# Gated graph layers on one core: rows normalized in place of their partial sums, and the second relu fused into the add of x

**Profile.** One profiled execution on the slowest core, in us unless ns is written; L12 is line 12 of the kernel. 1 busy time (PEld: TensorE's weight loads), 2 busy tenths in 40 slices (PEclk: granted clock), 3 DMA queues, 4 the chain that ended last, 5 costly groups with the idle time before them and its releaser, 6 DMA issues.

```text
span 1049.6 us, 10108 instructions
## 1 busy us (share of the span) xinstructions
PE 963.1 (92%) x4420; PEld 316.4 (30%) x4420; DVE 163.5 (16%) x244; ACT 115.8 (11%) x187; POOL 52.2 (5%) x67
## 2 busy tenths in 40 slices
PE   5777989999999999999999999999999999987932
PEld 1112323333333333333333333333333333322310
DVE  0000100200111110101111110102201012254553
ACT  1001100200100110011000110001200001232320
POOL 2000000000000000000000000000000000023333
PEclk9999999999999999999999999999999999998955
DMA  9999999999999999999799999999879999998000
GB/s 365 417 416 421 420 421 421 421 421 421 420 421 419 421 420 380 421 421 420 305 406 423 420 401 349 399 411 421 352 299 404 416 421 421 422 421 342 13 18 30
DMA packets 56908, 393.08 MB, mean 374 GB/s; under 512 B 6400, under 2 KB 8736, under 8 KB 9760
## 3 DMA queue, kind: packets, MB, share of 16 engines
q1 hardware_dynamic: 55440, 388.26, 90.0%
q0 software_dynamic: 1424, 4.17, 1.1%
HBM read 390.31 MB, written 2.10 MB: 374 GB/s over the span
## 4 chain that ended last, share of the span: by engine, by line
PE 75%; DMA 17%; DVE 3%; POOL 2%; issue 1%; SPq 1%; ACT 1%; POOLq 0%; DVEq 0%; ACTq 0%
PE shared_acc L556 36%; PE open_acc L547 17%; DMA ring<-adj_t 12%; PE nh_acc L547 4%; PE ni_acc L547 4%; PE r_acc L547 3%; PE z_acc L547 3%; PE shared_acc L547 2%; DMA held<-adj_t 2%; DMA out<-summed 2%; PE z_acc L634 2%; PE ni_acc L628 1%; POOL stats L518 1%; PE r_acc L625 1%; POOL summed L522 1%
## 5 line engine op out<-in xcount | busy, mean ns | idle before, releaser
L556 PE MATMUL shared_acc<-ring,xr 128*64 128x512 f32 x896 | 390.2, 592 | 2.0 <-DMA ring<-adj_t 2.0
L556 PE MATMUL shared_acc<-ring,hr 128*64 128x512 f32 x896 | 390.3, 593 | 0.0
L547 PE MATMUL open_acc<-ring,xr 128*64 128x512 f32 x896 | 208.9, 609 | 31.3 <-DMA ring<-adj_t 29.2
L556 PEld LDWEIGHTS shared_acc<-ring,xr 128*64 128x64 f32 x896 | 122.1, 137 | 253.8 <-issue 253.2
L556 PEld LDWEIGHTS shared_acc<-ring,hr 128*64 128x64 f32 x896 | 122.1, 137 | 0.0
L547 PEld LDWEIGHTS open_acc<-ring,xr 128*64 128x64 f32 x896 | 63.8, 139 | 169.9 <-issue 125.7
L547 PE MATMUL open_acc<-held,xr 128*64 128x512 f32 x256 | 58.0, 596 | 4.9 <-DMA held<-adj_t 4.9
L547 PE MATMUL open_acc<-ring,hr 128*64 128x512 f32 x224 | 50.4, 594 | 0.0
L547 PE MATMUL z_acc<-ring,hr 128*64 128x512 f32 x176 | 45.2, 592 | 0.0
L547 PE MATMUL r_acc<-ring,hr 128*64 128x512 f32 x176 | 45.2, 592 | 0.0
L399 DVE TENSOR_TENSOR gate_in<-open_acc,gate_in 64x512 f32<-64x512 f32 x16 | 10.2, 678 | 212.2 <-ACT gate_in L305 212.2
(11 more groups left out here) (84 smaller groups left out, 525.7 us busy)
## 6 DMA issues: line engine op xcount, KB each, us to landing
ring<-adj_t SPq DMA_DIRECT2D x336, 1024.0 KB, 16.2
held<-adj_t SPq DMA_DIRECT2D x32, 1024.0 KB, 17.7
xr<-x_rows SPq DMA_DIRECT2D x8, 256.0 KB, 20.9
x_keep<-x_pack POOLq DMA_DIRECT2D x8, 256.0 KB, 6.5
out<-summed POOLq DMA_DIRECT2D x7, 256.0 KB, 2.6
out<-summed SPq DMA_DIRECT2D x1, 256.0 KB, 2.2
squared<-wih_t POOLq DMA_DIRECT2D x2, 48.0 KB, 7.2
w_gate<-whh_t POOLq DMA_DIRECT2D x2, 48.0 KB, 7.0
```

The source lines that it names most:

```text
L547: done = pe.matmul(acc[h][own(t), :], rows_of[:, b.chunk, TQ * k + t, :], tile_of(b, k, t, h), start=first, stop=last)
L556: done = pe.matmul(shared_acc[h][own(z), :], rows_of[:, b.chunk, TQ * k + t, :], tile_of(b, k, t, h), start=first, stop=last)
```

**Timings so far.**

| | before |
|---|---|
| median of 3 runs | 1052.54 us (1050.76 to 1052.6) |
| time of the profiled execution | 1051.45 us |
| its span | 1049.6 us |
| TensorE (PE) busy | 963.1 us, 92% |
| VectorE (DVE) busy | 163.5 us, 16% |
| ScalarE (ACT) busy | 115.8 us, 11% |
| GpSimd (POOL) busy | 52.2 us, 5% |
| HBM read | 390.31 MB |
| mean granted clock of TensorE | 0.972 |

**Reference program.**

```python
def _ggc(x, adj, W, wih, whh, bih, bhh):
    m = adj @ (x @ W)
    gi = m @ wih.T + bih
    gh = x @ whh.T + bhh
    i_r, i_z, i_n = jnp.split(gi, 3, axis=-1)
    h_r, h_z, h_n = jnp.split(gh, 3, axis=-1)
    r = jax.nn.sigmoid(i_r + h_r)
    z = jax.nn.sigmoid(i_z + h_z)
    n = jnp.tanh(i_n + r * h_n)
    return (1.0 - z) * n + z * x

h = jax.nn.relu(_ggc(x, adj, W1, wih1, whh1, bih1, bhh1))
y = x + jax.nn.relu(_ggc(h, adj, W2, wih2, whh2, bih2, bhh2))
return (y - mean(y)) / sqrt(var(y) + 1e-5)        # over each row of 64
```

**Change tried.**

`summed` and `squared` are no buffers of their own any more: a row of the second layer is summed, centered and scaled in its own slice of `part`, and its squares go into its own slice of `xr`. `stats` has a set of its own for each row. The wait of the add on the store of the row before is gone. The relu of the second layer moves from ScalarE into VectorE's add of x (a maximum with 0, then the add), the last step of the mix writes `fresh` directly, and the turn waits for that step. The turn writes its columns in the order of the rows, so that readers of the bank go through it in straight order. The weights loaded at the start lie in `part` instead of `summed` and `squared`. The order of the blocks and of the steps is as before.

```diff
-        w_mid = summed[0:D, 0:2, :]
-        wih = squared[0:D, 0:6, :].rearrange("i (l a) d -> i l (a d)", l=2)
+        w_mid = part[0:D, NB - 1, 0:2 * D].rearrange("i (l d) -> i l d", l=2)
+        wih = part[0:D, NB - 2, 0:6 * D].rearrange("i (l o) -> i l o", l=2)
...
+        def summed(row):
+            return part[:, row.q, :].rearrange("p (t d) -> p t d", d=D)
+        def squared(row):
+            return xr[:, row.q, :, :]
...
             def relus(row):
                 act.wait_ge(new_ready, row.index + 1)
-                if row.index > NB:
-                    act.wait_ge(h_turned, row.index)
-                target = fresh[:, :] if row.layer else h_keep[:, row.q, :]
-                act.activation(target, work[:, :], ACT.Relu).then_inc(h_ready, 1)
+                act.activation(h_keep[:, row.q, :], work[:, :], ACT.Relu).then_inc(h_ready, 1)
...
-                if step == RELU:
+                if step == RELU and what.layer == 0:
...
             def pre_tanh(row):
-                if row.index:
+                if 0 < row.index <= NB:
                     dve.wait_ge(h_ready, row.index)
...
             def mix(row):
-                dve.tensor_tensor(work[:, :], work[:, :], new[:, :], ALU.add).then_inc(new_ready, 1)
+                if row.index > NB:
+                    dve.wait_ge(h_turned, row.index)
+                dve.tensor_tensor((fresh if row.layer else work)[:, :], work[:, :], new[:, :], ALU.add).then_inc(new_ready, 1)
 
             def norm(row):
                 n = row.index - NB
                 dve.wait_ge(h_turned, row.index + 1)
-                if n:
-                    dve.wait_ge(stored[0], 16 * n)
-                dve.tensor_tensor(summed[:, :, :].rearrange("p (h j) d -> p h j d", h=2), by_half(turned_bank(row)),
-                                  xr[:, row.q, :, :].rearrange("p (h j) d -> p h j d", h=2), ALU.add).then_inc(h_taken, 1)
+                dve.scalar_tensor_tensor(out=summed(row), in0=by_row(turned_bank(row)), scalar=0.0, in1=xr[:, row.q, :, :],
+                                         op0=ALU.max, op1=ALU.add).then_inc(h_taken, 1)
...
             def turn(row):
-                pe.wait_ge(h_ready, row.index + 1)
                 if row.layer:
+                    pe.wait_ge(new_ready, row.index + 1)
                     pe.wait_ge(z_gate_ready, row.index + 1)
+                else:
+                    pe.wait_ge(h_ready, row.index + 1)
...
-                bank = turned_bank(row)
+                turned = turned_bank(row)[:, :].rearrange("p (h j d) -> p h j d", h=2, d=D)
                 for j in range(JH):
-                    done = pe.transpose(bank[:, j * P:(j + 1) * P], source[:, j, :], ident[:, :])
+                    done = pe.transpose(turned[:, :, j, :], source[:, j, :], ident[:, :])
```

More of the change, by code:

```diff
@@ L170, in gated_graph_layers @@
         fresh = sb("fresh", [P, HALF])
-        summed = sb("summed", [P, KT, D])
-        squared = sb("squared", [P, KT, D])
-        stats = sb("stats", [P, 4, KT])
+        stats = sb("stats", [P, NB, 4, KT])
         minus_half = sb("minus_half", [P, KT])
@@ L244, in turned_bank, with by_row @@
             return z_acc if row.layer else ni_acc
-        def by_half(bank):
-            return bank[:, :].rearrange("p (j h d) -> p h j d", h=2, d=D)
+        def summed(row):
+            return part[:, row.q, :].rearrange("p (t d) -> p t d", d=D)
+        def squared(row):
+            return xr[:, row.q, :, :]
+        def by_row(bank):
+            return bank[:, :].rearrange("p (t d) -> p t d", d=D)
         def spread(column):
@@ L283, in _ @@
             sp.dma_start(out[last.q].rearrange("h p e -> p h e"),
-                         summed[:, :, :].rearrange("p (h j) d -> p h (j d)", h=2)).then_inc(stored[1], 16)
+                         summed(last).rearrange("p (h j) d -> p h (j d)", h=2)).then_inc(stored[1], 16)
             sp.wait_ge(stored[0], 16 * (NB - 1))
@@ L339, in relus @@
                 act.wait_ge(new_ready, row.index + 1)
-                if row.index > NB:
-                    act.wait_ge(h_turned, row.index)
-                target = fresh[:, :] if row.layer else h_keep[:, row.q, :]
-                act.activation(target, work[:, :], ACT.Relu).then_inc(h_ready, 1)
+                act.activation(h_keep[:, row.q, :], work[:, :], ACT.Relu).then_inc(h_ready, 1)
             def keep_rows(row):
                 act.wait_ge(h_turned, row.index + 1)
-                act.activation(hr[:, row.q, :, :].rearrange("p (h j) d -> p h j d", h=2), by_half(turned_bank(row)),
-                               ACT.Copy).then_inc(hr_ready, 1)
+                act.activation(hr[:, row.q, :, :], by_row(turned_bank(row)), ACT.Copy).then_inc(hr_ready, 1)
             for at, n, step, what in steps:
@@ L439, in norm @@
                 dve.wait_ge(h_turned, row.index + 1)
-                if n:
-                    dve.wait_ge(stored[0], 16 * n)
-                dve.tensor_tensor(summed[:, :, :].rearrange("p (h j) d -> p h j d", h=2), by_half(turned_bank(row)),
-                                  xr[:, row.q, :, :].rearrange("p (h j) d -> p h j d", h=2), ALU.add).then_inc(h_taken, 1)
+                dve.scalar_tensor_tensor(out=summed(row), in0=by_row(turned_bank(row)), scalar=0.0, in1=xr[:, row.q, :, :],
+                                         op0=ALU.max, op1=ALU.add).then_inc(h_taken, 1)
                 dve.wait_ge(h_taken, n + 1)
-                dve.tensor_reduce(stats[:, 0, :], summed[:, :, :], AX.X, ALU.add).then_inc(mean_ready, 1)
+                dve.tensor_reduce(stats[:, n, 0, :], summed(row), AX.X, ALU.add).then_inc(mean_ready, 1)
             def scale(row):
@@ L450, in scale @@
                     dve.wait_ge(mean_ready, n + 1)
-                    then_next(dve.tensor_scalar(stats[:, 1, :], stats[:, 0, :], 1.0 / D, None, ALU.mult))
-                    then_next(dve.tensor_tensor(summed[:, :, :], summed[:, :, :], spread(stats[:, 1, :]), ALU.subtract))
-                    then_next(dve.tensor_tensor(squared[:, :, :], summed[:, :, :], summed[:, :, :], ALU.mult))
+                    then_next(dve.tensor_scalar(stats[:, n, 1, :], stats[:, n, 0, :], 1.0 / D, None, ALU.mult))
+                    then_next(dve.tensor_tensor(summed(row), summed(row), spread(stats[:, n, 1, :]), ALU.subtract))
+                    then_next(dve.tensor_tensor(squared(row), summed(row), summed(row), ALU.mult))
                 else:
                     dve.wait_ge(squares_ready, n + 1)
-                then_next(dve.tensor_reduce(stats[:, 2, :], squared[:, :, :], AX.X, ALU.add))
-                dve.tensor_scalar(stats[:, 3, :], stats[:, 2, :], 1.0 / D, EPS, ALU.mult, ALU.add).then_inc(var_ready, 1)
+                then_next(dve.tensor_reduce(stats[:, n, 2, :], squared(row), AX.X, ALU.add))
+                dve.tensor_scalar(stats[:, n, 3, :], stats[:, n, 2, :], 1.0 / D, EPS, ALU.mult, ALU.add).then_inc(var_ready, 1)
                 if row is rows[-1]:
                     dve.wait_ge(root_ready, n + 1)
-                    dve.tensor_tensor(summed[:, :, :], summed[:, :, :], spread(stats[:, 0, :]), ALU.mult).then_inc(norm_ready, 1)
+                    dve.tensor_tensor(summed(row), summed(row), spread(stats[:, n, 0, :]), ALU.mult).then_inc(norm_ready, 1)
             for at, n, step, what in steps:
@@ L510, in center @@
                 pool.wait_ge(mean_ready, n + 1)
-                then_next(pool.tensor_scalar(stats[:, 1, :], stats[:, 0, :], 1.0 / D, None, ALU.mult))
-                then_next(pool.tensor_tensor(summed[:, :, :], summed[:, :, :], spread(stats[:, 1, :]), ALU.subtract))
-                pool.tensor_tensor(squared[:, :, :], summed[:, :, :], summed[:, :, :], ALU.mult).then_inc(squares_ready, 1)
+                then_next(pool.tensor_scalar(stats[:, n, 1, :], stats[:, n, 0, :], 1.0 / D, None, ALU.mult))
+                then_next(pool.tensor_tensor(summed(row), summed(row), spread(stats[:, n, 1, :]), ALU.subtract))
+                pool.tensor_tensor(squared(row), summed(row), summed(row), ALU.mult).then_inc(squares_ready, 1)
             def scale(row):
@@ L517, in scale @@
                 pool.wait_ge(var_ready, n + 1)
-                pool.tensor_tensor(stats[:, 0, :], stats[:, 3, :], minus_half[:, :], ALU.pow).then_inc(root_ready, 1)
+                pool.tensor_tensor(stats[:, n, 0, :], stats[:, n, 3, :], minus_half[:, :], ALU.pow).then_inc(root_ready, 1)
                 if row is rows[-1]:
@@ L521, in scale @@
                 pool.wait_ge(root_ready, n + 1)
-                pool.tensor_tensor(summed[:, :, :], summed[:, :, :], spread(stats[:, 0, :]), ALU.mult).then_inc(norm_ready, 1)
+                pool.tensor_tensor(summed(row), summed(row), spread(stats[:, n, 0, :]), ALU.mult).then_inc(norm_ready, 1)
                 pool.wait_ge(norm_ready, n + 1)
                 pool.dma_start(out[row.q].rearrange("h p e -> p h e"),
```

(2 more changed lines are left out.)

**Effect.** The edit saved 2.6% of the run time.

| | before | changed |
|---|---|---|
| median | 1052.0 us (1050.76 to 1052.6, 4 runs) | 1024.18 us (1023.63 to 1025.68, 4 runs) |
| profiled execution, its span | 1051.45 us, 1049.6 us | 1023.63 us, 1021.8 us |
| TensorE, VectorE, ScalarE, GpSimd busy | 963.1, 163.5, 115.8, 52.2 us | 957.2, 164.1, 110.7, 52.1 us |
| mean granted clock of TensorE | 0.972 | 0.987 |

The ratio of the changed kernel to the kernel before is 0.9739, with a 95% interval of 0.9722 to 0.9756. It is 27.8 us faster; 1027 us had been forecast.

What follows compares the result with a forecast made beforehand. Up to about 940 us TensorE and the adj stream bound it, then closing the second layer's rows with a store in the loop. 13, about 3, 4.8 and 4.8 us sum to 25.6 us: 1027 us, range 1022 to 1032.5 us.

Steps and rivals of the forecast that it cites:

- Blocks still running: While blocks still run: earlier z matmuls near 944 and 965.49 us and fewer relu waits, 13 us at the last block.
- the first term: While blocks still run: the z matmuls near 944 us come about 2.8 us earlier.
- The stream doesn't take it back: Stream of adj: last loads land near 967 us, some 6 us before TensorE would want them.
- The sixth row: Its gates don't wait for an add, about 3 us more, so its turn comes some 16 us earlier.
- The cycle of the last rows: Turn to turn falls from 12.9 to about 10.5 us, z at half clock; two cycles give 4.8 us.
- The last add: Last row's add waits until 1040.53 us for a store though its turn ended at 1035.7 us; gives 4.8 us.
- GpSimd's scaling of a row: In the last rows, GpSimd's scaling of one row still fits inside the next row's cycle.
- The relu: Relu waits ahead of turns give 1 to 1.5 us; the last rows' cycle also runs without the relu.
- The way to slower: Split transpose writes or two-operation add beside GpSimd's work cost more than waits give, ending near 1056 us; slower 0.02.

**Why the prediction was right, and which terms were mis-sized.**

**The main cause.** The change made the kernel 27.8 us faster because VectorE's add of x into a row no longer waits for the store of the row before. Before, every row used one buffer. The add waited 40.0 us in all for stores. The z matmuls of the next row share a bank with the transposed row and waited for the add, 15.1 us in all. On ScalarE the tanh stands behind z's sigmoid, so the tanh and the mix waited too. With that one wait put back into the changed kernel it took 1052.21 us, ratio to the kernel before 1.0001 (0.9992 to 1.0011). With the wait put back for the last three rows alone it took 1035.3 us, 11.1 us over the changed kernel.

**Blocks still running, 13 us forecast.** The prediction named the z matmuls at 944 us (2.8 us), those at 965 us (6.5 us), 2.4 us of matmuls at half clock after that idle time, and 1 to 1.5 us of waits for the relu. The r matmuls of the sixth row, behind the last block, came 13.38 us earlier, 0.36 of which were there before the stage began. Term by term: from the first row's gates to the third's z, 2.83 us, which holds 0.67 us of relu; to the fourth's z, 7.21 us, which holds 0.64 us of relu; to the fifth row's r (979.85 to 967.13 us) another 2.32 us of clock; and 0.66 us of relu at the turn before the sixth. So the 2.8 us of the first term came out only with a wait for the relu in them; the relu's waits are 2.0 us in all. The idle time of 6.50 us, after which the clock was at half, is gone. TensorE's granted clock between 960 and 980 us was 0.83 before (0.50, that is 1.2 GHz, from 964 to 970 us) and is 1.00 now. The Trainium skill, "TensorE: Matmul & The Clock Gate", section "What's actually happening", says that a monitor of TensorE's activity passes either half or all of the pulses of a 2.4 GHz clock. The trace agrees: z took 1.98 us after the idle time and takes 1.08 us without it.

**The stream doesn't take it back.** This step held, with less to spare than it said. The last load of adj is issued at 949.0 us in the changed kernel and lands 18.5 us later, at 967.5 us; before, it was issued at 952.2 us and landed 16.3 us later. TensorE comes to this quarter about 1.7 us after 970.0 us, where it came to it 1.7 us after 982.7 us. So some 4 us are left where about 6 us had been forecast.

**The sixth row, about 3 us more and its turn some 16 us earlier.** Its z matmuls gained 2.26 us more and its turn 1.06 us more, 3.3 us together, which makes 16.70 us.

**The cycle of the last rows: the term that was mis-sized.** The prediction took about 10.5 us from turn to turn, with z at half clock, and so 4.8 us for two cycles. The sum comes to that when r and n are taken at half clock too, as the first of the last two cycles before had them. The cycles measured 9.31 and 9.32 us, and gave 7.2 us. In the kernel before, TensorE stood idle between n and z until the add was done (1.75 and 2.57 us), and z too ran at half clock (1.98 us). In the second of these cycles the clock had come back for n, as this line of the timeline before shows, and z was slow again at 1028.35 us, after the idle time:

```profile
1025.18 0.59 PE L628 MATMUL ni_acc<-gate_in,w_gate 64*64 64x512 f32 x1
```

Now r, n and z follow each other without a gap; r begins at half clock (1.97 and 1.89 us), the clock is back by the end of n, and z runs at full clock (1.08 us). With turn, r, n and z all at half clock, as in the first of the cycles before, z would end 6.9 us after its turn begins (1.06 + 1.90 + 2.0 + 1.98 us); in the trace it ends 5.2 and 5.4 us after. Taking the wait out from between n and z shortened z too, as it had with the z at 965 us, where the prediction did count it. How much of z runs at half clock is not the same after every such idle time: with the wait put back for the last three rows alone z took 1.97 us after 2.91 us of idle time and 1.33 us after 2.50 us.

**The last add, 4.8 us.** The forecast was that the last row's add of x would save another 4.8 us, its own wait for a store. It came 4.80 us earlier than its turn alone would bring it (28.68 less 23.88 us).

**What the sum left out.** The prediction had GpSimd's scaling of a row fit inside the next row's cycle, and it does, but GpSimd's work then runs beside steps of VectorE that it had not met before. From the last add to the end took 9.07 us before and takes 9.95 us now. The small multiplication of VectorE for the last row's mean (L453) took 1.03 us where it had taken 0.17. It now starts just behind a 128x512 operation of GpSimd, which the old kernel had finished by then. Inside the cycles the first step of the mix took 1.23 and 1.01 us instead of 0.69, again beside GpSimd. So the cycles gained 1.7 and 1.5 us by the clock and gave back 0.5 and 0.3 us. With the 7.2 us in place of 4.8 and 0.9 us given back at the end, and the other terms at 16.7 and 4.8 us, the sum is 27.8 us, where 25.6 us had been forecast. The forecast came this near partly by luck, as its misses have different signs: 2.4 us too little for the cycles and 0.7 us too little up to the sixth row's turn (0.36 us of which is no part of the change), against 0.9 us that it did not take off at the end.

**The relu.** The prediction put it inside both the early waits and the cycle, and did not say that it counts only with the store gone. With the relu back on ScalarE and no wait on stores the kernel took 1027.78 us, 3.6 us over the changed one, and with the old order of the columns besides 1026.59 us, 2.4 us over it. That is what is left of two effects: with the relu back the turn comes later, but the first step of the mix no longer meets GpSimd's operation and takes 0.69 us. With the relu moved and the wait in place nothing was gained (1052.21 us). While the store was in the loop, the path from the mix went through the variance, the scaling and the store to the add, and the relu and the turn ran beside it. A saving on the shorter of two parallel paths shows only when the longer one is cut.

**The way to slower.** It had been that the turn's split writes, the add with two operations or GpSimd's work beside it would cost more than the waits give back. GpSimd's work did lengthen steps of VectorE, by 0.5, 0.3 and 0.9 us, far less than the waits gave. The add takes 0.69 us in both kernels, the turns 0.75 or 1.13 us by the clock in both. With the old order of the columns, the relu on ScalarE and the rows' own buffers the kernel took 1026.59 us (1026.05 to 1027.14), with the new order and the same relu 1027.78 us (1026.78 to 1028.73). The ranges overlap, so a cost of up to about a microsecond isn't excluded, and a gain of the straight order isn't there.

**What to carry to other kernels.**

A buffer that is reused one step later puts the whole way of its store into the loop: here the store's own 2.6 to 6.9 us, and the variance, the power and the scaling that had to come before it. Look for a wait whose releaser is a DMA out of the chip, follow what waits for the waiter, and look for dead space (here a consumed partial sum and a consumed input) that gives each step a buffer of its own. When costing the gain, walk the shorter cycle anew at the clock that it will have, since matmuls that stood behind the wait may run at full clock once it is gone, and look at which operations of VectorE and GpSimd will now meet.

**What the runs showed of the hardware.**

In the kernel before, a store of 256 KB issued by GpSimd took 6.77 and 6.89 us to land while the stream of adj kept the DMA engines busy, and 2.60 to 2.61 us once it had ended. The Trainium skill, "DMA: Bandwidth & Descriptors", section "Anatomy of one DMA — SWDGE (gpsimd) path", gives about 2.0 us fixed plus the bytes at 436 GB/s, by which 256 KB would be an estimated 2.6 us. The quiet stores agree; those beside the stream took 4.2 to 4.3 us more.

Some VectorE operations that start while a GpSimd operation runs are longer here than alone. These are rows of VectorE's timeline of the changed kernel:

```profile
998.62 1.23 DVE L434 TENSOR_TENSOR work<-h_keep,new 128x512 f32<-128x512 f32 x1 [0.83 <-ACT new L342]
999.89 0.69 DVE L436 TENSOR_TENSOR work<-work,z_gate 128x512 f32<-128x512 f32 x1
...
1008.17 1.01 DVE L434 TENSOR_TENSOR work<-h_keep,new 128x512 f32<-128x512 f32 x1 [0.83 <-ACT new L342]
...
1013.29 1.03 DVE L453 TENSOR_SCALAR stats<-stats 128x8 f32<-128x8 f32 x1
```

And these are rows of GpSimd's timeline in the same execution:

```profile
998.27 1.04 POOL L515 TENSOR_TENSOR xr<-part 128x512 f32<-128x512 f32 x1
...
1007.59 1.04 POOL L515 TENSOR_TENSOR xr<-part 128x512 f32<-128x512 f32 x1
...
1013.26 1.04 POOL L524 TENSOR_TENSOR part<-part,stats 128x512 f32<-128x512 f32 x1
```

Take the plain durations (0.69 us for L434, 0.17 us for L453) off the ends of the three VectorE rows and they would have started at 999.16, 1008.49 and 1014.15 us, each 0.14 or 0.15 us before the recorded end of the GpSimd row that had begun first (999.31, 1008.63 and 1014.30 us). The Trainium skill, "SBUF — State Buffer", section "Who interferes with whom", says that the two engines share a pair of ports as an exclusive lock, taken by a VectorE operation with two inputs in SBUF against a GpSimd operation that reads SBUF, or by a tensor_scalar in a two-port mode, and that the second to come waits for the first to finish. The three rows agree with that. Other rows bear on it too. With the relu back on ScalarE the first step of the mix starts only after GpSimd's operation has ended (at 1002.45 us against 1001.74 us) and takes 0.69 us. The second step ahead of the tanh (L430), which takes only one of its inputs from SBUF, starts at 1006.64 us, while GpSimd's L514 runs (1006.47 us and 1.04 us long), and takes 0.69 us too. So the 0.5, 0.3 and 0.9 us go with the overlap; no run changed GpSimd's work alone.
